# Second probability buffers in two attention stages, with a new order of work

### What is the reference?

```python
def _L0_attn_b_ref(x, w_kv_down, w_kv_up, w_q, w_out):      # latent
    kv = (x @ w_kv_down) @ w_kv_up
    k, v = kv[..., :HD], kv[..., HD:]
    q = x @ w_q                                             # reshaped to heads
    att = einsum('bqhd,bkhd->bhqk', q, k) * HEAD_SIZE ** -0.5
    att = softmax(where(causal, att, -inf), axis=-1)
    return einsum('bhqk,bkhd->bqhd', att, v).reshape(Bx, Tx, HD) @ w_out

def _L1_attn_a_ref(x, Wq, bq, Wk, bk, Wv, bv, Wo, bo, Whel, bhel):   # helical
    q, k, v = x @ Wq.T + bq, x @ Wk.T + bk, x @ Wv.T + bv
    q_hel = einsum('bshd,hed->bshe', qh, Whel) + bhel       # k_hel likewise
    qn = _scramble(_l2norm(q_hel.reshape(b, s, h, p, 2)))   # kn likewise
    helical = einsum('bhpsc,bhptc->bhst', qn, kn) / p
    dot = einsum('bshd,bthd->bhst', qh, kh) / sqrt(hd)
    attn = softmax(0.5 * dot + 0.5 * helical, axis=-1)
    return einsum('bhst,bthd->bshd', attn, vh).reshape(b, s, e) @ Wo.T + bo
```

### What does the change do?

In latent attention, `prob` gets a second buffer, picked by the parity of the step; the exponentials of a step wait for the transposes of two steps before instead of one. On PE, the first projection (`project(n, k, 0)`) moves ahead of the two transposes. In helical attention, `prob` is doubled likewise, by the parity of the turn, and the separate tile `norm` goes: the logarithm is written to `inv_n` and the exponential works there in place. The inverse root and the unit vectors of a group are made one body later (`m - 2` instead of `m - 1`), and the clamp goes to the end of VectorE's body. ScalarE's body begins with the inverse root, then lays its copies between the four pairs of exponentials. VectorE's body puts the two `units` calls behind the first and the second pair of maxima, ahead of `components`.

```diff
# latent_attention
-        prob, probT = ph.sb("prob", [P, 2, TRI]), ph.sb("probT", [P, 2, TRI])
+        prob, probT = ph.sb("prob", [P, 2, 2, TRI]), ph.sb("probT", [P, 2, TRI])
...
                     if a:
                         score(n - 1, 1 - k)
-                    if o:
-                        turn(n - 2, 0)
-                        turn(n - 2, 1)
                     if q:
                         project(n, k, 0)
+                    if o:
+                        turn(n - 2, k, 0)
+                        turn(n - 2, k, 1)
                     if y:
                         output(n - 3)
...
-                    reached(act, turned, 2 * n + h - 1)
+                    reached(act, turned, 2 * n + h - 3)
...
-                skewed(act, STEPS, 1, body)
+                skewed(act, STEPS, 3, body)
# helical_attention
-            norm = ps.sb("norm", [P, 2, SEQ])
-            prob, probT = ps.sb("prob", [P, UNITS, 2, SEQ]), ps.sb("probT", [P, UNITS, 2, SEQ])
+            prob, probT = ps.sb("prob", [P, 2, UNITS, 2, SEQ]), ps.sb("probT", [P, UNITS, 2, SEQ])
... ScalarE, inverse_root
-                        nc.scalar.activation(norm[:].rearrange("p i s -> p (i s)"), n2[:, j].rearrange("p i s -> p (i s)"),
-                                             ACT.Ln, scale=1 / SCALE).then_inc(norm_ok, 1)
+                        reached(act, unit_ok, 2 * m - 2)
+                        root = inv_n[:, j].rearrange("p i s -> p (i s)")
+                        nc.scalar.activation(root, n2[:, j].rearrange("p i s -> p (i s)"), ACT.Ln, scale=1 / SCALE
+                                             ).then_inc(norm_ok, 1)
...
-                        reached(act, turned, UNITS * (a - 1) + u + 1)
+                        reached(act, turned, UNITS * (a - 2) + u + 1)
... ScalarE, body
-                        r, a, o, w = m - 1, m - 3, m - 4, m - 5
+                        r, a, o, w = m - 2, m - 3, m - 4, m - 5
+                        if live(r, TURNS):
+                            inverse_root(r, k % 2)
+                        if live(a, TURNS):
+                            exps(a, k - 3, 0)
                         if live(w, TURNS):
                             keep_out(w, (k - 5) % KINDS)
+                        if live(a, TURNS):
+                            exps(a, k - 3, 1)
                         if live(o, TURNS):
                             keep_turned(o, 0)
-                        if live(r, TURNS):
-                            inverse_root(r, (k - 1) % 2)
                         if live(a, TURNS):
-                            for u in range(UNITS):
-                                exps(a, u)
+                            exps(a, k - 3, 2)
+                            exps(a, k - 3, 3)
                         if live(o, TURNS):
                             keep_turned(o, 2)
                             keep_turned(o, 3)
... VectorE, body
-                        r, a, o = m - 1, m - 3, m - 4
+                        c, r, a, o = m - 1, m - 2, m - 3, m - 4
                         if live(a, TURNS):
                             maximum(a, 0)
                             maximum(a, 1)
                         if live(r, TURNS):
-                            clamp(r, (k - 1) % 2)
+                            units(r, k % 2, 0)
                         if live(o, TURNS):
                             keep_turned(o)
                         if live(a, TURNS):
                             maximum(a, 2)
                             maximum(a, 3)
+                        if live(r, TURNS):
+                            units(r, k % 2, 1)
                         if live(m, TURNS):
                             components(m, k, 0)
                             components(m, k, 1)
-                        if live(r, TURNS):
-                            units(r, (k - 1) % 2, 0)
-                            units(r, (k - 1) % 2, 1)
+                        if live(c, TURNS):
+                            clamp(c, (k - 1) % 2)
```

More of the change, by code:

```diff
@@ L660, in stage, with normalise @@
                     nc.gpsimd.tensor_copy(xs[:, k, :], latT[:, bass.ds((n % BATCH) * SEQ, SEQ)]).then_inc(staged, 1)
-                def normalise(n, h):
+                def normalise(n, k, h):
                     pool.wait_ge(inv_ok, 2 * n + h + 1)
                     for t, (a, b) in enumerate(((0, P), (P, TRI))):
-                        ins = nc.gpsimd.tensor_tensor(prob[:, h, a:b], prob[:, h, a:b],
+                        ins = nc.gpsimd.tensor_tensor(prob[:, k, h, a:b], prob[:, k, h, a:b],
                                                       inv[:, h, t:t + 1].broadcast_to([P, b - a]), ALU.mult)
@@ L673, in body @@
                     if o:
-                        normalise(n - 2, 1)
+                        normalise(n - 2, k, 1)
                     if a:
-                        normalise(n - 1, 0)
+                        normalise(n - 1, 1 - k, 0)
                 pool.wait_ge(wq_in, 16)
@@ L717, in score, with turn @@
                                          stop=True).then_inc(score_mm, 1)
-                def turn(n, h):
+                def turn(n, k, h):
                     pe.wait_ge(prob_ok, 2 * n + h + 1)
@@ L722, in turn @@
                     for b in range(3):
-                        ins = nc.tensor.transpose(ps_turn[:, h, b * P:(b + 1) * P], prob[:, h, b * P:(b + 1) * P],
+                        ins = nc.tensor.transpose(ps_turn[:, h, b * P:(b + 1) * P], prob[:, k, h, b * P:(b + 1) * P],
                                                   sh.ident[:])
@@ L783, in keep, with exps @@
                         nc.scalar.activation(qkv[:, k, 2, :], proj[:, 1, 0:SEQ], ACT.Copy).then_inc(kept, 1)
-                def exps(n, h):
+                def exps(n, k, h):
                     act.wait_ge(low_ok, 2 * n + h + 1)
-                    reached(act, turned, 2 * n + h - 1)
+                    reached(act, turned, 2 * n + h - 3)
                     for t, (a, b) in enumerate(((0, P), (P, TRI))):
-                        nc.scalar.activation(prob[:, h, a:b], ps_score[:, h, a:b], ACT.Exp, bias=low[:, h, t:t + 1],
+                        nc.scalar.activation(prob[:, k, h, a:b], ps_score[:, h, a:b], ACT.Exp, bias=low[:, h, t:t + 1],
                                              accum_out=total[:, h, t:t + 1]).then_inc(exp_ok, 1)
@@ L794, in body @@
                     if a:
-                        exps(n - 1, 0)
+                        exps(n - 1, 1 - k, 0)
                     if q:
@@ L798, in body @@
                     if a:
-                        exps(n - 1, 1)
+                        exps(n - 1, 1 - k, 1)
                     if q:
@@ L1947, in score, with turn @@
                                     ins.then_inc(score_mm, 1)
-                    def turn(o, u):
+                    def turn(o, k, u):
                         pe.wait_ge(exp_ok, 8 * o + 2 * u + 2)
@@ L1961, in turn @@
                                 ins = nc.tensor.transpose(ps_turn[:, u % 2, t * SEQ + c * P:t * SEQ + (c + 1) * P],
-                                                          prob[:, u, c, t * P:(t + 1) * P], sh.ident[:])
+                                                          prob[:, k % 2, u, c, t * P:(t + 1) * P], sh.ident[:])
                         ins.then_inc(turned, 1)
@@ L1984, in body @@
                         if live(o, TURNS):
-                            turn(o, 0)
-                            turn(o, 1)
+                            turn(o, k - 4, 0)
+                            turn(o, k - 4, 1)
                         if live(m, TURNS):
@@ L1989, in body @@
                         if live(o, TURNS):
-                            turn(o, 2)
-                            turn(o, 3)
+                            turn(o, k - 4, 2)
+                            turn(o, k - 4, 3)
                     pe.wait_ge(bare, 1)
@@ L2000, in inverse_root, with exps @@
                         reached(act, inv_ok, m)
-                        nc.scalar.activation(norm[:].rearrange("p i s -> p (i s)"), n2[:, j].rearrange("p i s -> p (i s)"),
-                                             ACT.Ln, scale=1 / SCALE).then_inc(norm_ok, 1)
+                        reached(act, unit_ok, 2 * m - 2)
+                        root = inv_n[:, j].rearrange("p i s -> p (i s)")
+                        nc.scalar.activation(root, n2[:, j].rearrange("p i s -> p (i s)"), ACT.Ln, scale=1 / SCALE
+                                             ).then_inc(norm_ok, 1)
                         act.wait_ge(norm_ok, m + 1)
[L2004 to L2008, removed]
+                        nc.scalar.activation(root, root, ACT.Exp, scale=-0.5).then_inc(inv_ok, 1)
+                    def exps(a, k, u):
                         act.wait_ge(low_ok, UNITS * a + u + 1)
-                        reached(act, turned, UNITS * (a - 1) + u + 1)
+                        reached(act, turned, UNITS * (a - 2) + u + 1)
                         for c in range(2):
```

(2 more changed lines are left out.)

### Where does the old version spend its time?

One profiled execution on the slowest core, in us unless ns is written; L12 is line 12 of the kernel. 1 busy time (PEld: TensorE's weight loads), 2 busy tenths in 40 slices (PEclk: granted clock), 3 DMA queues, 4 the chain that ended last, 5 costly groups with the idle time before them and its releaser, 6 DMA issues. The chain is left out here.

```text
span 3807.2 us, 83916 instructions
## 1 busy us (share of the span) xinstructions
PE 3253.0 (85%) x23994; PEld 2540.8 (67%) x23994; DVE 2332.2 (61%) x6725; ACT 1928.4 (51%) x5270; POOL 1423.1 (37%) x2114
## 2 busy tenths in 40 slices
PE   6999999999997966999999795688888848559877
PEld 5888888888886754777777574355555536438756
DVE  5666666666665456666666545278888635576544
ACT  4666666666664533555555442366666623333223
POOL 2222222222222452444444254055555304236334
PEclk9999999999998988999999897899999969789978
DMA  8300000000001220000000121000111122100012
GB/s 136 49 1 5 4 1 5 4 1 5 4 1 35 62 61 10 3 3 4 3 3 8 35 67 56 7 30 27 38 32 32 24 49 61 41 1 12 12 41 80
DMA packets 150298, 100.12 MB, mean 26 GB/s; under 512 B 28240, under 2 KB 140128, under 8 KB 149920
## 3 DMA queue, kind: packets, MB, share of 16 engines
q1 hardware_dynamic: 139296, 77.24, 9.1%
q0 software_dynamic: 10112, 20.84, 1.7%
q10 hardware_dynamic: 768, 0.53, 0.1%
HBM read 39.53 MB, written 37.52 MB: 20 GB/s over the span
## 5 line engine op out<-in xcount | busy, mean ns | idle before, releaser
L352 POOL TENSOR_TENSOR aa_prob<-aa_prob,aa_inv 128x128 f32<-128x128 f32 (+1 forms) x512 | 288.2, 584 | 817.2 <-DVE aa_inv L569 800.8
L665 POOL TENSOR_TENSOR ab_prob<-ab_prob,ab_inv 128x128 f32<-128x128 f32 (+1 forms) x512 | 248.2, 506 | 353.8 <-DVE ab_inv L821 353.8
L375 PE MATMUL aa_proj<-aa_xs,aa_w 128*128 128x256 f32 x1280 | 355.4, 392 | 12.4 <-DMA aa_w<-in_L_attn_a_W_qkv 11.0
L484 ACT ACTIVATE aa_qkv<-aa_proj 128x512 f32<-128x512 f32 x384 | 229.4, 597 | 249.8 <-PE aa_proj L375 196.0
L789 ACT ACTIVATE ab_prob<-ab_ps_score,ab_low 128x128 f32<-128x128 f32 (+1 forms) x512 | 210.2, 418 | 185.5 <-DVE ab_low L815 183.7
L1897 POOL TENSOR_TENSOR lm_sq<-lm_comp 128x512 f32<-128x512 f32 x128 | 161.2, 1259 | 252.7 <-DVE lm_comp L2063 240.5
L271 PE MATMUL n_turned<-ident,XN 128*128 128x128 f32 x256 | 55.1, 366 | 228.3 <-DVE XN L253 228.2
L375 PEld LDWEIGHTS aa_proj<-aa_xs,aa_w 128*128 128x128 f32 x1280 | 213.8, 191 | 44.7 <-issue 12.5
L501 ACT ACTIVATE aa_prob<-aa_minus,aa_low 128x128 f32<-128x128 f32 (+1 forms) x512 | 225.4, 444 | 0.9 <-DVE aa_low L561 0.9
L2052 DVE TENSOR_REDUCE lm_low<-lm_ps_score 128x2 f32<-128x512 f32 x256 | 164.4, 684 | 94.9 <-PE lm_ps_score L1943 94.9
L495 ACT ACTIVATE aa_th_su<-aa_look_su 128x384 f32<-128x384 f32 x256 | 125.7, 491 | 188.7 <-PE aa_look_su L419 188.7
(11 more groups left out here) (548 smaller groups left out, 9185.9 us busy)
## 6 DMA issues: line engine op xcount, KB each, us to landing
rt_pairs<-rt_empty SPq DMA_DIRECT2D x2, 4615.0 KB, 43.6
lm_feat<-la_qk SPq DMA_DIRECT2D x64, 128.0 KB
rt_slots<-rt_empty SPq DMA_DIRECT2D x2, 2515.5 KB, 44.6
lm_staged<-la_stack SPq DMA_DIRECT2D x32, 128.0 KB, 2.2
lm_feat<-la_qk SPq DMA_DIRECT2D x256, 8.0 KB
XN<-rt_back SPq DMA_DIRECT2D x8, 512.0 KB, 5.8
aa_w<-in_L_attn_a_W_qkv SPq DMA_DIRECT2D x8, 384.0 KB
fa_xin<-rt_back SPq DMA_DIRECT2D x8, 320.0 KB, 5.7
```

The costliest lines, as they stand in the source:

```text
L352: ins = nc.gpsimd.tensor_tensor(prob[:, h, a:b], prob[:, h, a:b], inv[:, h, t:t + 1].broadcast_to([P, b - a]), ALU.mult)
L375: ins = nc.tensor.matmul(proj[:, i * SEQ:(i + 1) * SEQ], w[:, m, :], xs[:, k, :], start=True, stop=True)
L484: nc.scalar.activation(qkv[:, k, j, :, :].rearrange("p a b -> p (a b)"), proj[:], ACT.Copy, scale=SCALE if j == 0 else 1.0).then_inc(kept, 1)
L665: ins = nc.gpsimd.tensor_tensor(prob[:, h, a:b], prob[:, h, a:b], inv[:, h, t:t + 1].broadcast_to([P, b - a]), ALU.mult)
```

### What were the times without the change?

| what | value |
|---|---|
| time, median of 3 runs | 3811.66 us (3809.21 to 3812.41) |
| profiled execution, its own time | 3809.58 us |
| profiled execution, span | 3807.2 us |
| PE, VectorE (DVE), ScalarE (ACT), GpSimd (POOL) busy over the span | 85%, 61%, 51%, 37% |
| latent stage, 1500 to 1560 us: busy of 60 us | PE 57.38, DVE 36.54, ACT 32.17, POOL 27.16; clock 1.00 |
| helical stage, 2640 to 2700 us: busy of 60 us | PE 51.33, DVE 48.21, ACT 41.54, POOL 30.66; clock 1.00 |
| first and last transpose of latent probabilities | 1483.3 and 2121.7 us |
| first and last transpose of helical probabilities | 2490.6 and 3040.9 us |

### Faster or slower?

Change in run time: -2.5%.

| what | before | after |
|---|---|---|
| time, median of 4 runs | 3810.43 us | 3715.22 us (3710.79 to 3718.68) |
| ratio after to before | | 0.9747, 95% interval 0.9733 to 0.9762 |
| span of the profiled execution | 3807.2 us | 3713.0 us |
| latent: first to last transpose of probabilities | 638.4 us | 578.3 us |
| helical: first to last transpose of probabilities | 550.3 us | 512.4 us |

The kernel is 95.2 us faster. The two stages give back 60.1 and 37.9 us by these marks. Together that is 3.8 us more than the spans differ by; the remainder lies between and around the stages and was not followed.

The account below looks back on a forecast made before the run. Latent attention was taken as nearly bound by PE, helical attention after the change by VectorE's order. Gains of 50 and 51 us sum to 101, giving 3711 us; the prediction was 3712 us, range 3682 to 3762.

Parts of the forecast that it names:

- helical term: Helical attention: with the root out of the 8.76 us loop, a turn takes 7.97 us; gain 0.79 x 64 = 51 us.
- The latent term: Latent attention: PE's two stalls, 0.41 and 0.17 us a step over 128 steps, shrink; at most 74 us, counted 50.
- The cut to 50: Latent attention: 50 of 74 us, because ScalarE's loop nearly equals PE's and projection reaches new weights sooner at pair changes.
- VectorE's order then sets a turn of 7.97 us: Helical loop: maxima 1.29, unit vectors 1.19, copy 0.69, maxima 1.29, unit vectors 1.19, scores 2.32 us; 7.97 in all.
- the second product of unit vectors: Helical attention, VectorE's loop: the second unit vectors entry, counted at 1.19 us like the first.
- The way to a slower kernel: Late root delays first exponential, output copy, next helical projection: 9.5 us loop, no latent gain, 3859 us; slower 0.04.

### Why the total was right, and where the helical term was wrong

The main cause: in both stages the second buffer lets a step's exponentials run without the transposes of the step before, and most of what the new orders bring comes only with it: with one buffer put back in latent attention alone its stage took 618.4 us instead of 578.3, and with one buffer put back in helical attention alone that stage took 548.5 us instead of 512.4. The latent stage got 60.1 us shorter and the helical stage 37.9 us, measured from the first to the last transpose of probabilities; the kernel went from 3810.4 to 3715.2 us, and 3712 had been forecast. That the total came out within 4 us is partly luck: one term was 10 us too small and the other 13 us too large.

*The latent term, 50 us: mechanism right, size 10 us short.* The forecast took two stalls of PE, 0.41 us a step for GpSimd's normalised probabilities and 0.17 us for the last exponential, at most 74 us, and counted on 50. The first stall went away altogether, and the second fell from 20.4 us over 119 steps to 8.9 us, in 52 of 116 steps. An ordinary step went from 5.00 to 4.46 us. The cut to 50 was meant for two things. One was ScalarE's loop being as long as PE's; that cost little, as the 8.9 us that are left of the second stall show. The other was weights that come late at a change of head pair: a step into a new pair takes 6.02 to 6.18 us, where it took 5.43 to 5.60 before, so it lies some 1.6 us over an ordinary step, against some 0.5 before, and over 7 changes that gives back about 8 us. Neither half of the change does this alone. With one buffer and the new order the stage took 618.4 us, with two buffers and the old order 638.4, and before the change 638.4; with both it took 578.3. So the order is worth 20 us alone and the buffer nothing, and the buffer is worth 40 us on top of the order: the projection hides GpSimd's product, but it also pushes the transposes back, and with one buffer the exponentials wait for them (244.5 us over 102 steps).

*The helical term, 51 us: the sum came out near, by a wrong step.* That the root would leave the loop was right: exponentials start 0.74 us behind the first maximum instead of 3.37. The step that failed is that VectorE's order then sets a turn of 7.97 us. An undisturbed turn (one pass of the loop, four heads) takes 7.6 us, and PE sets it: PE is busy 49.4 of 50 us there, and VectorE sits idle 0.6 us for PE's scores ahead of the first maximum of each turn. The term that was mis-sized is the second product of unit vectors: entered at 1.19 us, it took 0.67, at a place where GpSimd is idle; with 0.67 in it the forecast's sum for VectorE is 7.45 us, less than PE takes. The mean turn is nevertheless about 8.1 us (512.4 over 63 turns), close to the forecast's 7.97 by chance and for a reason that the forecast did not hold: SyncE's issue queue. In the turns with copies of finished heads it needs 9.6 us a turn, the staged input (that of the next helical projection) comes late, PE waits up to 4.70 us, and then works at a lower clock. With the same copies spread evenly over all turns, instead of lying in every other eight, the kernel took 3680.85 us instead of 3715.22, the stage 481.7 us instead of 512.4, and the granted clock was 1.00 from 2450 to 2890 us. So the change to the engines is worth 68.6 us in this stage once the queue is out of the way (550.3 to 481.7), of which the queue held back 30.7. (The even copies were not tried with the kernel before; PE hardly waited for staged input there.)

The queue's need could have been read before the change. The timeline of SyncE's queue in the kernel before:

```profile
2695.49 3.03 SPq L1856 DMA_DIRECT2D lm_feat<-la_qk  x4
2698.65 0.54 SPq L1858 DMA_DIRECT2D lm_feat<-la_qk  x1
2699.35 3.46 SPq L1840 DMA_DIRECT2D XNT<-la_stack  x4
2702.93 1.56 SPq L1843 DMA_DIRECT2D XNT<-la_qk  x2
...
2713.76 0.71 SPq L1863 DMA_DIRECT2D lm_staged<-la_stack  x1
2714.70 3.04 SPq L1856 DMA_DIRECT2D lm_feat<-la_qk  x4
```

Two turns take 19.2 us (2695.49 to 2714.70), 9.6 each, against 8.7 for the engines. The surplus of 0.9 us over 8 turns, some 7 us, stayed within the lead that SyncE gains in the turns without copies: PE waited only 0.2 us for the staged input between 2520 and 3030 us. At 7.6 us the surplus is 2.0 x 8 = 16 us, more than the lead covered: PE's waits for the staged input came to 21.2 us between 2460 and 2930 us.

*The way to a slower kernel* in the forecast was that the root, first on ScalarE, would hold back the first exponential. The root is in fact fed late, by up to 1.0 us, but it runs while PE makes the scores, and the first exponential starts only 0.74 us behind the first maximum. What does delay that exponential is the single buffer: with one buffer in the helical stage and all else as changed, the stage took 548.5 us, as before the change (550.3), because the exponentials waited 143.5 us for transposes over 111 waits, and the helical projection waited behind them. The forecast credited this gain to the root's move; the runs show that the move and the new orders without the second buffer give under 2 us. The second buffer with the old orders was not run in this stage. In the trace of the kernel before, no exponential of the stage waits for a transpose; they stand behind the root, so by that trace the buffer alone would have freed little.

### What carries over to other kernels?

When a loop gets shorter, look at everything that feeds it at its old pace: add up what each issue queue does in its fullest turn and compare that with the new period, not with the old one. A second buffer and a new order of work can each be worth little alone (0 and 20 us in latent attention) and 60 us together, so neither should be judged by trying it without the other. When a sum comes out right, compare its terms with the trace all the same; here 98 us arrived where 101 had been summed, with one term 10 us short and the other 13 us long, and a further 34 us lay in a queue.

### What did the runs show of the hardware?

*VectorE beside GpSimd.* The product that makes unit vectors, both inputs in SBUF, takes 0.67 to 0.68 us when GpSimd is idle and 1.21 to 1.23 us while GpSimd adds the squares and copies values; in the kernel before, where both halves met GpSimd's squares and sums, its median was 1.21. GpSimd's copy of values stretches too: 0.70 us beside this product, and 0.24 us in the kernel before, where it stood beside the maxima. The clamp went the other way, from 0.42 us to 0.97 us, since the change moved it beside GpSimd's squares. The maxima, which read PSUM, take 1.29 us a pair beside GpSimd's squares and 1.27 us without them. The Trainium skill, "SBUF — State Buffer", section "Who interferes with whom", says that a "DVE instruction with two SBUF inputs contends with a GpSimd instruction that reads SBUF", and that reductions on trn2 do not; the product and the maxima agree. The clamp has one SBUF input, so the quoted sentence does not cover it.

*The clock after a wait.* In the changed kernel the granted clock was 0.86 of full speed over a stretch with waits of 4.70 and 2.70 us for staged input, and 1.00 over stretches without such waits; right behind the wait of 4.70 us eight transposes took 1.97 us, and 1.09 before it, so they ran near the lower of the two levels (1.2 instead of 2.4 GHz). Of the 30.7 us that the late input cost, PE's waits for it make up 21 (35.3 us of such waits in the whole stage, 14.1 with the copies spread); the slower matmuls behind them are most of the rest: in the six turns behind waits of 1.42 to 4.70 us PE took 6.7 to 8.2 us from the start of the helical projection to the start of the output, against 5.4 us in an ordinary turn, 13 us more in all, of which the turns that follow catch up a part. The Trainium skill, "TensorE: Matmul & The Clock Gate", section "HAM oscillation — how this bites in real kernels", describes the same pattern of a wait for data followed by matmuls at the lower clock.

*The cost of issuing.* Each transfer of finished heads took SyncE 0.8 to 0.9 us to issue (3.45 us for four, 1.56 us for two), and the row of issues, not the transfer, was the limit: the 16 DMA engines were busy 16% of that stretch. The Trainium skill, "DMA: Bandwidth & Descriptors", section "Issuing engines are not separate DMA queues", calls the sequencer's time "usually small relative to the DMA itself"; here it was what the stage waited for.
